# A graph network's gather loop on TensorE and VectorE: loop bodies of four steps in place of eight, with four one-hot buffers

## The chip, the cores and the metric

The program runs on one NeuronCore of a Trainium2 chip. The metric is the device time of one execution in microseconds (us), shown as the median of three. The engines are called as the profile calls them: PE (TensorE's matrix multiplications; PEld is its weight loads, and PEldq and PEq its sequencer), DVE (VectorE), ACT (ScalarE), POOL (GpSimd), SP (SyncE). A trailing q (DVEq, SPq) is that engine's sequencer: register operations, loads into registers, branches, waits.

## The reference

Two layers on 6250 nodes of width 512 and 100,000 edges, sorted by their destination. The change touches layer 0 alone.

```python
h = jnp.maximum(_layernorm(x, axis=-1), 0.0)
# layer 0
agg = jax.ops.segment_sum(h[src], dst, num_segments=N)
deg = jax.ops.segment_sum(jnp.ones_like(dst, jnp.float32), dst, num_segments=N)
mean_nb = agg / jnp.maximum(deg, 1.0)[:, None]
z = jax.nn.relu(mean_nb @ W_l.T + b_l + h @ W_r.T)
x = x + batch_norm(z)
# layer 1: attention over the same edges, again a sum per destination, a norm and a residual
```

## The kernel before

Layer 0's sum over edges is done by matrix products with one-hot matrices. Destinations are cut into 49 windows of 128 nodes (WINDOWS), edges into 391 groups of 256 (GROUPS, two tiles of 128). A group whose edges straddle two windows is used twice, so there are 440 steps (STEPS), some 9 to a window, each one pair of window and group.

The function `aggregate` holds the loop. For each group POOL issues two indirect DMAs that gather 256 rows of h, high and low half side by side, into one of U = 8 places of `rows` (line 822). SP takes note of each landing (line 831) and counts `ready` up; from a table `last_t`, which says how far the count `ps_made` of finished steps must have come, it then frees the place that lies four groups back (lines 833 to 835). For each step DVE compares the edges' destinations with a row of lane numbers, which gives two 128 x 128 one-hot matrices in `hot` (`one_hot`, line 879). PE multiplies them with the rows into `pss` (line 992, four products of 512 columns) and with ones into `psc` (line 994, the degrees) and counts `ps_made` up.

PE's loop (line 980) has a body of U = 8 steps, written out. Each step loads four numbers of its table `use_t` into registers (`load_values`, line 1005), branches on whether it opens a window (line 986), waits for `hot_made` (line 989) and for `ready`, and issues its products. Where a window opens, PE first multiplies an earlier window by the weights (`multiply`, 24 products, line 964) and transposes the next one (`turn`, lines 952 and 955). That code stands in the body once for each step, behind branches.

DVE's loop (line 927) also has a body of eight steps: one `one_hot`, and then `close_before` for the step that lies BEHIND = 3 back. If that step opened a window (branch of line 910), DVE waits until PE has finished the step before it, takes the degree's reciprocal (`degree`, lines 885 and 887), then takes the low halves of what PE has turned (`low_parts`, lines 891 and 892) and writes an older window's result (`flush`, lines 898 to 906). This code, too, stands in the body once per step.

`hot` has U = 8 places. `ps_made` starts at U, so that `one_hot` of step s, which waits for `ps_made` of s + 1, may run when step s - 8 is finished. Constants of U in DVE's waits and in `last_t` follow from this start. POOL's gathers are written out in full; SP has a loop of eight groups.

Of the kernel before, what the change touches and what calls it, by code (L numbers as in the profile page):

```python
# [20 lines left out]
F16 = mybir.dt.float16  # L21
# [3 lines left out]
ds = bass.ds  # L25

P = 128
# [4 lines left out]
def build(nc, x, src, dst, W_l, b_l, W_r, gamma0, beta0, Wq, Wk, Wv, gamma1, beta1, out):  # L32
# [7 lines left out]
    G = 2  # L40
    GE = G * P
    GROUPS = -(-E // GE)
    U = 8
    H = 2
    ITERS = -(-(GROUPS + WINDOWS - 1) // U)
    STEPS = ITERS * U
# [16 lines left out]
    def sb(ctx, name, shape, dt=F32):  # L63
        return ctx.enter_context(nc.sbuf_tensor(name, shape, dt))
# [12 lines left out]
    with life:  # L77
# [17 lines left out]
        last_t = sb(early, "last_t", [1, TS], I16)  # L95
# [18 lines left out]
        def prepare(w_l16, w_r16, bias, unscale):  # L114
# [3 lines left out]
            with ExitStack() as ctx:  # L118
# [20 lines left out]
                step = sb(ctx, "step", [P, TS])  # L139
# [17 lines left out]
                ps_g = pb(ctx, "ps_g", [P, 512])  # L157
# [14 lines left out]
                def _(block):  # L172
# [104 lines left out]
                    def _(dve):  # L277
                        done = [0]

                        def then(ins):  # L280
                            done[0] += 1
                            ins.then_inc(chain, 1)
                            dve.wait_ge(chain, done[0])
# [29 lines left out]
                        for k in range(3):  # L313
# [6 lines left out]
                        then(nc.vector.tensor_scalar(slot_i[:, :], slot_i[:, :], U - 1, None, ALU.bitwise_and))  # L320
                        then(nc.vector.tensor_scalar(use_t[:, 3::4], slot_i[:, :], float(G * 2 * D), None, ALU.mult))
                        dve.wait_ge(summed_g, 1)
                        then(nc.vector.scalar_tensor_tensor(last_t[:, 0:GROUPS], step[0:1, 0:GROUPS], float(U + 1), ps_g[0:1, 0:GROUPS],
                                                            ALU.add, ALU.add))
                        for k in range(2):
                            dve.wait_ge(w_in[k], 16)
# [452 lines left out]
        def aggregate(w_l16, w_r16, bias, S1, S2):  # L779
# [5 lines left out]

            with ExitStack() as ctx:
                rows = sb(ctx, "rows", [P, U * G * 2 * D], F16)
                hot = sb(ctx, "hot", [P, U, G, P], F16)
                ones16 = sb(ctx, "ones16", [P, 2], F16)
                ident16 = sb(ctx, "ident16", [P, P], F16)  # L790
                rd = sb(ctx, "rd", [P, 1])
# [17 lines left out]
                BEHIND = 3  # L809
# [5 lines left out]
                def _(block):  # L815
# [9 lines left out]
                    @block.sync  # L825
                    def _(sp):
                        LAG = U // 2

                        def pass_on(n, i, u, release=True):
                            sp.wait_ge(rows_in[u], 16 * G * (i + 1))  # L830
                            sp.sem_inc(ready, 1)
                            if release:
                                last = sp.value_load(last_t[0:1, ds(n - LAG, 1)], min_val=1, max_val=U + STEPS)
                                sp.wait_ge(ps_made, last)
                                sp.sem_inc(free, 1)  # L835

                        for u in range(U):
                            pass_on(u, 0, u, u >= LAG)
                        with sp.Fori(1, GROUPS // U) as i:
                            for u in range(U):  # L840
                                pass_on(i * U + u, i, u)
                        for n in range(GROUPS // U * U, GROUPS):
                            pass_on(n, n // U, n % U)
# [23 lines left out]
                    @block.vector  # L867
                    def _(dve):
                        nc.vector.memset(ones16[:, :], 1.0).then_inc(const, 1)
                        nc.vector.memset(S1[:, :], 0.0).then_inc(zeroed, 1)  # L870
                        nc.vector.memset(S2[:, :], 0.0).then_inc(zeroed, 1)
                        dve.wait_ge(zeroed, 2)
                        dve.sem_inc(taken, 1)
                        dve.sem_inc(low, 1)

                        def one_hot(i, u):
                            s = i * U + u
                            dve.wait_ge(ps_made, s + 1)
                            nc.vector.tensor_tensor(hot[:, u, :, :], lane[:, :].unsqueeze(1).to_broadcast([P, G, P]),  # L879
                                                    rel_t[:, ds(s * G, G)].unsqueeze(2).to_broadcast([P, G, P]),  # L880
                                                    ALU.is_equal).then_inc(hot_made, 1)

                        def degree(w, par):
                            dve.wait_ge(averaged, w + 2)
                            nc.vector.tensor_scalar(rd[:, :], psc[:, ds(par, 1)], 1.0, None, ALU.max).then_inc(counted, 1)
                            dve.wait_ge(counted, w + 1)
                            nc.vector.reciprocal(rd[:, :], rd[:, :]).then_inc(rd_ready, 1)

                        def low_parts(w):
                            dve.wait_ge(high, w + 1)  # L890
                            nc.vector.tensor_tensor(mT[:, 1, :], ps_m0[:, :], mT[:, 0, :], ALU.subtract)  # L891
                            nc.vector.tensor_tensor(hT[:, 1, :], ps_h0[:, :], hT[:, 0, :], ALU.subtract).then_inc(low, 1)

                        def flush(w, n=P):
                            base = w * IN_FLUSH
                            to, kept = sums[:, ds(w * WIDTH, D)], sums[0:n, ds(w * WIDTH, D)]
                            dve.wait_ge(products, w + 2)
                            nc.vector.scalar_tensor_tensor(pre[:, :], ps_z[:, :], 2.0 ** -15, bias[:, :], ALU.mult, ALU.add).then_inc(flushing, 1)
                            dve.wait_ge(flushing, base + 1)
                            dve.sem_inc(taken, 1)  # L900
                            nc.vector.tensor_scalar(to, pre[:, :], 0.0, None, ALU.max).then_inc(flushing, 1)
                            dve.wait_ge(flushing, base + 2)
                            nc.vector.tensor_tensor(S1[0:n, :], S1[0:n, :], kept, ALU.add).then_inc(flushing, 1)
                            nc.vector.tensor_tensor(sq[0:n, :], kept, kept, ALU.mult).then_inc(flushing, 1)
                            dve.wait_ge(flushing, base + 4)
                            nc.vector.tensor_tensor(S2[0:n, :], S2[0:n, :], sq[0:n, :], ALU.add).then_inc(flushing, 1)

                        def close_before(s):
                            [new] = load_values(mybir.EngineType.DVE, past_t[0], s, 1, 1)
                            with dve.If(new):  # L910
                                w = dve.value_load(back_t[0][0:1, ds(s, 1)], min_val=0, max_val=WINDOWS - 1)
                                [par] = load_values(mybir.EngineType.DVE, par_t, s - 1, 1, D)
                                dve.wait_ge(ps_made, s + U)
                                alone(dve)
                                degree(w, par)
                                [second] = load_values(mybir.EngineType.DVE, past_t[1], s, 1, 1)
                                with dve.If(second):
                                    low_parts(dve.value_load(back_t[1][0:1, ds(s, 1)], min_val=0, max_val=WINDOWS - 1))
                                [third] = load_values(mybir.EngineType.DVE, past_t[2], s, 1, 1)
                                with dve.If(third):  # L920
                                    flush(dve.value_load(back_t[2][0:1, ds(s, 1)], min_val=0, max_val=WINDOWS - 1))

                        for u in range(U):
                            one_hot(0, u)
                            if u > BEHIND:
                                close_before(u - BEHIND)
                        with dve.Fori(1, ITERS) as i:
                            for u in range(U):
                                one_hot(i, u)
                                close_before(i * U + u - BEHIND)  # L930
                        for s in range(STEPS - BEHIND, STEPS):
                            close_before(s)
                        dve.wait_ge(ps_made, U + STEPS)
                        degree(WINDOWS - 1, (WINDOWS - 1) % 2 * D)
                        low_parts(WINDOWS - 2)
                        flush(WINDOWS - 3)
                        low_parts(WINDOWS - 1)
                        flush(WINDOWS - 2)
                        flush(WINDOWS - 1, LAST)

                    @block.tensor
                    def _(pe):
                        pe.sem_inc(ps_made, U)
                        pe.sem_inc(products, 1)
                        pe.wait_ge(const, 2)

# [30 lines left out]
                            nc.tensor.matmul(pss[:, ds(par, D)], zero[0:1, 0:P], zero[0:1, :], start=True, stop=False, skip_group_check=True)  # L977
                            nc.tensor.matmul(psc[:, ds(par, 2)], zero[0:1, 0:P], zero[0:1, 0:2], start=True, stop=False, skip_group_check=True)

                        with pe.Fori(0, ITERS) as i:  # L980
                            for u in range(U):
                                s = i * U + u
                                par, new, need, ring = load_values(mybir.EngineType.PE, use_t, s * 4, 4, (U - 1) * G * 2 * D)
                                par = nc.s_assert_within(par, 0, D, skip_runtime_bounds_check_because="0 or D by how the tables are made")
                                need = nc.s_assert_within(need, 1, GROUPS)
# [519 lines left out]
```

## Time and profile before

| | |
|---|---|
| median of 3 runs (lowest to highest) | 4018.3 us (4014.36 to 4018.95) |
| profiled execution, its own time | 4018.98 us |
| its span, first to last instruction | 4017.2 us |
| gather loop of layer 0, from its first product to its last step | 191.1 to 1738.8 us |
| layer 0's tail and norm | to about 1860 us |
| the second layer | to the end |

The page's head gives each engine's busy time, and its slices show where in the span an engine works. A busy share says little in the gather loop, since the sequencers' own work (register loads, branches) counts as idle; what an engine waits for there is read from the spacing of its instructions in the timeline, beside the sequencer's own records in the view of a source line. Where several things are needed before an instruction, the view of waits names the last one whose semaphore came, even if the engine's own sequencer got there later.

### The profile page before, as it was taken

The page shows a single profiled execution, that of the slowest core. Times are in us where ns is not written, and L with a number is a line of the kernel's source. Part 1 is how long each engine was busy: PE and PEld are TensorE (multiplying, and loading weights), DVE is VectorE, ACT ScalarE, POOL GpSimd, SP SyncE. Part 2 cuts the span into 40 slices and gives each one's busy share as a digit, 9 for nine tenths or more (in the row PEclk, how much of TensorE's full clock was granted, in tenths as well). Part 3 has the DMA queues.
Part 4 walks back from the last instruction along what each step waited for, and adds up shares of the span by engine and source line. Part 5 has one row for each costly group of instructions (what it writes and reads, how often), then busy time and mean ns, then how long its engine had stood idle before and what let it go on. Part 6 is the DMA issues. An engine that isn't in the chain of part 4 may idle for free. (4 is left out here: it accounts for less than half of the span.)

```text
span 4017.2 us, 65002 instructions
## 1 busy us (share of the span) xinstructions
PE 3130.1 (78%) x12049; PEld 1576.7 (39%) x12050; DVE 2501.3 (62%) x4630; ACT 1693.0 (42%) x6315; POOL 1859.3 (46%) x1831
## 2 busy tenths in 40 slices
PE   2077777777777777758999899999999999999750
PEld 1022332222233222226888544444444444444310
DVE  6612222222222222235555699999999999999999
ACT  2500000000000000012222499999999999999520
POOL 1164445445444455401111355555555555555456
PEclk7556666666667666679999899999999999999875
DMA  3664444444444444413444588887887888888437
GB/s 113 218 174 127 127 129 136 136 132 136 133 127 127 132 139 135 134 36 134 153 144 149 205 272 277 279 277 270 279 281 267 277 281 272 274 279 281 134 111 215
DMA packets 256798, 753.25 MB, mean 188 GB/s; under 512 B 46419, under 2 KB 47203, under 8 KB 256454
## 3 DMA queue, kind: packets, MB, share of 16 engines
q0 software_dynamic: 189664, 615.80, 48.2%
q1 hardware_dynamic: 59802, 122.00, 9.4%
q10 hardware_dynamic: 7020, 12.80, 0.8%
q14 instruction: 301, 2.47, 0.2%
q8 instruction: 11, 0.18, 0.0%
HBM read 725.16 MB, written 77.83 MB: 200 GB/s over the span
## 5 line engine op out<-in xcount | busy, mean ns | idle before, releaser
L822 POOL DMA_INDIRECT rows<-h_d,nat_t x782 | 760.5, 972 | 917.7 <-SPq L835 566.3
L1156 POOL DMA_INDIRECT kv<-kv_d,src_t x880 | 876.7, 996 | 634.5 <-PE psw L1302 464.8
L1178 ACT ACTIVATE kv<-kv,wgt 128x64 f32<-128x64 f32 x4400 | 1096.9, 334 | 0.0
L992 PE MATMUL pss<-rows,hot 128*128 x1760 | 711.4, 534 | 348.0 <-DVE hot L879 131.1
L1299 PE MATMUL psa<-kv,hot 128*128 128x512 f32 x1760 | 863.4, 613 | 29.2 <-ACT kv L1178 27.9
L853 ACT CAST mT<-ps_m 128x512 f16<-128x512 f32 x49 | 28.7, 585 | 1465.6 <-PE ps_m L955 1465.6
L1208 DVE TENSOR_TENSOR kv<-kv,ps_q 128x1024 f32<-128x1024 f32 x440 | 534.5, 1215 | 32.6 <-PE ps_q L1283 23.8
L1221 DVE TENSOR_REDUCE score<-kv 128x16 f32<-128x1024 f32 x440 | 532.9, 1211 | 0.0
L879 DVE TENSOR_TENSOR hot<-lane,rel_t 128x256 f16<-128x256 f32 x440 | 187.5, 427 | 521.6 <-issue 327.8
L1299 PEld LDWEIGHTS psa<-kv,hot 128*128 128x128 f32 x1760 | 303.3, 189 | 396.6 <-issue 388.1
L1283 PE MATMUL ps_q<-sums,hotT 128*128 x1760 | 454.1, 381 | 0.1
L992 PEld LDWEIGHTS pss<-rows,hot 128*128 128x128 f16 x1760 | 157.3, 109 | 620.5 <-issue 585.1
L891 DVE TENSOR_TENSOR mT<-ps_m,mT 128x512 f16<-128x512 f32 x49 | 33.9, 692 | 478.3 <-ACT hT L854 478.3
L1302 PE MATMUL psw<-parts,hot 128*128 128x16 f32 x880 | 302.0, 415 | 0.0
L964 PE MATMUL ps_z<-w_r,hT 128*128 128x512 f16 x588 | 230.8, 574 | 86.8 <-issue 80.4
L462 POOL TENSOR_TENSOR x_sb<-x_sb,C_bc 128x512 f32<-128x512 f32 x49 | 63.7, 1302 | 460.5 <-DMA x_sb<-in_x 460.5
L1302 PEld LDWEIGHTS psw<-parts,hot 128*128 128x128 f32 x880 | 167.5, 190 | 211.0 <-issue 211.0
L1214 DVE TENSOR_TENSOR kv<-kv,wgt 128x384 f32<-128x384 f32 x440 | 242.4, 551 | 0.3 <-ACT wgt L1171 0.3
L628 PE MATMUL ps_o<-w_hi,hT_hi 128*128 128x512 f32 x588 | 236.2, 402 | 0.0
L628 PE MATMUL ps_o<-w_lo,hT_hi 128*128 128x512 f32 x588 | 234.9, 400 | 0.0
L628 PE MATMUL ps_o<-w_hi,hT_lo 128*128 128x512 f32 x588 | 231.1, 393 | 0.0
L1283 PEld LDWEIGHTS ps_q<-sums,hotT 128*128 128x128 f16 x1760 | 172.7, 98 | 110.3 <-issue 2.2
(212 smaller groups left out, 3672.0 us busy)
## 6 DMA issues: line engine op xcount, KB each, us to landing
kv_d<-o_sb SPq DMA_DIRECT2D x49, 512.0 KB, 2.9
kv<-kv_d,src_t POOLq DMA_INDIRECT x880, 5.3
h_d<-sums SPq DMA_DIRECT2D x49, 256.0 KB, 2.2
x_d<-x_sb SPq DMA_DIRECT2D x49, 256.0 KB, 3.2
h_d<-h SPq DMA_DIRECT2D x49, 256.0 KB, 3.3
h1b<-h_d SPq DMA_DIRECT2D x49, 256.0 KB, 2.7
x1b<-x_d SPq DMA_DIRECT2D x49, 256.0 KB, 3.8
rows<-h_d,nat_t POOLq DMA_INDIRECT x782, 3.8
```

What stands on the lines that cost most here:

```text
L628: last = nc.tensor.matmul(ps_o[par][k][:, :], a, b[:, k, c, :], start=(c == 0 and j == 0), stop=(c == KC - 1 and j == 2))
L822: pool.indirect_dma_start(at_ring(n % U, g), None, h0_d[0:N, :], bass.IndirectOffsetOnAxis(nat_t[:, n * G + g:n * G + g + 1], 0)).then_inc ...
L964: last = nc.tensor.matmul(ps_z[:, :], given[:, part, c * P:(c + 1) * P], weights[:, of, c, :], start=(k == c == part == of == 0), stop=(k ...
L992: nc.tensor.matmul(pss[:, ds(par, D)], hot[:, u, g, :], rows[:, ds(ring + (g * 2 + part) * D, D)], start=False, stop=(g == G - 1 and part ...
L1156: pool.indirect_dma_start(kv[:, u, g, :], None, kv_d[0:N, :], bass.IndirectOffsetOnAxis(src_t[:, m:m + 1], 0), bounds_check=limit, oob_is_ ...
L1178: last = nc.scalar.mul(v, v, wgt[:, u, g * HEADS + h:g * HEADS + h + 1])
L1208: nc.vector.tensor_tensor(k, k, ps_q[u % 2][:, :].rearrange("p (g d) -> p g d", g=G), ALU.mult).then_inc(multiplied, 1)
L1214: nc.vector.tensor_tensor(v, v, w.unsqueeze(3).to_broadcast([P, G, HEADS - HA, DH]), ALU.mult)
L1221: nc.vector.tensor_reduce(score[:, u, :].rearrange("p (g h) -> p g h", g=G), kv[:, u, :, 0:D].rearrange("p g (h d) -> p g h d", h=HEADS), ...
L1283: last = nc.tensor.matmul(ps_q[u % 2][:, g * D:(g + 1) * D], hotT[:, u % 2, g * P:(g + 1) * P], slots[:, ds(col * 2 + k * D, D)], start=(k ...
L1299: nc.tensor.matmul(pss[:, ds(par, D)], hot[:, u, g, :].bitcast(F32), kv[:, u, g, D:2 * D], start=False, stop=(g == G - 1), skip_group_chec ...
L1302: last = nc.tensor.matmul(psc[:, 0:2 * HEADS], hot[:, u, g, :], parts[:, u % 4, g, :, :].rearrange("p t h -> p (t h)"), start=False, stop= ...
```

## The change

PE's and DVE's loops are given a constant of their own, HU = 4: their bodies hold four steps, and they run over STEPS / 4 = 110 rounds where they ran over 55. DVE's first round, which stands ahead of its loop, is four steps too. `hot` has four places in place of eight, `ps_made` starts at 4, and every constant that followed from that start goes with it (DVE's waits, `last_t`). `rows` keeps its eight places, and POOL, SP and ACT keep their loops.

```diff
-    U = 8
+    U, HU = 8, 4
...
-                        then(nc.vector.scalar_tensor_tensor(last_t[:, 0:GROUPS], step[0:1, 0:GROUPS], float(U + 1), ps_g[0:1, 0:GROUPS],
+                        then(nc.vector.scalar_tensor_tensor(last_t[:, 0:GROUPS], step[0:1, 0:GROUPS], float(HU + 1), ps_g[0:1, 0:GROUPS],
...
-                hot = sb(ctx, "hot", [P, U, G, P], F16)
+                hot = sb(ctx, "hot", [P, HU, G, P], F16)
...
                         def one_hot(i, u):
-                            s = i * U + u
+                            s = i * HU + u
                             dve.wait_ge(ps_made, s + 1)
...
-                                dve.wait_ge(ps_made, s + U)
+                                dve.wait_ge(ps_made, s + HU)
...
-                        for u in range(U):
+                        for u in range(HU):
                             one_hot(0, u)
                             if u > BEHIND:
                                 close_before(u - BEHIND)
-                        with dve.Fori(1, ITERS) as i:
-                            for u in range(U):
+                        with dve.Fori(1, STEPS // HU) as i:
+                            for u in range(HU):
                                 one_hot(i, u)
-                                close_before(i * U + u - BEHIND)
+                                close_before(i * HU + u - BEHIND)
...
-                        dve.wait_ge(ps_made, U + STEPS)
+                        dve.wait_ge(ps_made, HU + STEPS)
...
-                        pe.sem_inc(ps_made, U)
+                        pe.sem_inc(ps_made, HU)
...
-                        with pe.Fori(0, ITERS) as i:
-                            for u in range(U):
-                                s = i * U + u
+                        with pe.Fori(0, STEPS // HU) as i:
+                            for u in range(HU):
+                                s = i * HU + u
```

## Rows read from the trace of the kernel before

**Rows 1.** The page: its first line.

```profile
span 4017.2 us, 65002 instructions
```

**Rows 2.** Stages: from:to, length, busy us (instructions) by engine, PEclk, DMA, GB/s.

```profile
190.00:1740.00 1550.00, 1117.06 (x4402) 459.37 (x4403) 399.02 (x852) 78.72 (x142) 755.67 (x778) 0.67 0.47 133
```

**Rows 3.** Waits of the loop's stretch: engine and tile, releaser, us, times, longest.

```profile
POOL rows L822 <- SPq L835: 566.3, 128, 12.9
...
PE pss L992 <- DVE hot L879: 131.1, 121, 1.9
```

**Rows 4.** PE's timeline, steps 165, 167, 168: start, us, line, [idle before <-releaser].

```profile
768.01 1.03 PE L992 MATMUL pss<-rows,hot 128*128 x2 [0.63 <-SPq L831]
...
773.11 1.03 PE L992 MATMUL pss<-rows,hot 128*128 x2 [0.63 <-SPq L831]
...
776.03 1.03 PE L992 MATMUL pss<-rows,hot 128*128 x2 [1.01 <-DVE hot L879]
```

**Rows 5.** Sequencer records of PE: line, times, ns min/median/max, first and last start.

```profile
L1005 PEldq TENSOR_LOAD <-use_t x440: 983/988/1175, 184.0 to 1736.9; - x147
...
L980 PEldq FUSED_REGOPS  x55: 68/68/78, 183.8 to 1711.0; - x55
...
L980 PEldq COMPARE_BRANCH  x55: 76/208/223, 211.5 to 1739.4; - x55
```

**Rows 6.** PE's timeline, steps 170 to 172 and 174: a window opens within the body.

```profile
782.33 4.17 PE L964 MATMUL ps_z<-w_r,hT 128*128 128x512 f16 x12 [1.84 <-issue]
...
790.35 0.60 PE L992 MATMUL pss<-rows,hot 128*128 x2
...
791.57 0.60 PE L992 MATMUL pss<-rows,hot 128*128 x2 [0.15 <-SPq L831]
...
794.12 0.60 PE L992 MATMUL pss<-rows,hot 128*128 x2 [1.49 <-issue]
...
799.22 1.03 PE L992 MATMUL pss<-rows,hot 128*128 x2 [1.49 <-issue]
```

**Rows 7.** PE's timeline, steps 215 and 216: the body's end behind an opening.

```profile
950.58 0.60 PE L992 MATMUL pss<-rows,hot 128*128 x2
...
952.24 0.60 PE L992 MATMUL pss<-rows,hot 128*128 x2 [0.59 <-SPq L831]
```

**Rows 8.** DVE's timeline around the opening of rows 6.

```profile
770.73 0.43 DVE L879 TENSOR_TENSOR hot<-lane,rel_t 128x256 f16<-128x256 f32 x1 [4.29 <-PE psc L994]
774.19 0.42 DVE L879 TENSOR_TENSOR hot<-lane,rel_t 128x256 f16<-128x256 f32 x1 [3.03 <-issue]
...
780.83 0.16 DVE L885 TENSOR_SCALAR rd<-psc 128x1 f32 x1 [1.67 <-PE psc L994]
...
796.20 0.85 DVE L879 TENSOR_TENSOR hot<-lane,rel_t 128x256 f16<-128x256 f32 x2
```

**Rows 9.** Sequencer records of DVE's loop edge between 766 and 771 us.

```profile
L927 DVEq COMPARE_BRANCH  x1: 56/56/56, 766.7 to 766.7; - x1
L927 DVEq FUSED_REGOPS  x1: 63/63/63, 770.5 to 770.5; - x1
```

**Rows 10.** Instruction queue: packets, MB; first 190 to 1740 us, then 1860 to 3900.

```profile
q14 instruction: 277, 2.27, 0.5%
...
q14 instruction: 16, 0.13, 0.0%
```

**Rows 11.** PE's steps 192 and 193, and DVE's one-hots for them.

```profile
864.17 1.03 PE L992 MATMUL pss<-rows,hot 128*128 x2 [1.19 <-DVE hot L879]
...
867.01 1.03 PE L992 MATMUL pss<-rows,hot 128*128 x2 [0.93 <-DVE hot L879]
...
863.59 0.42 DVE L879 TENSOR_TENSOR hot<-lane,rel_t 128x256 f16<-128x256 f32 x1 [3.39 <-PE psc L994]
866.37 0.48 DVE L879 TENSOR_TENSOR hot<-lane,rel_t 128x256 f16<-128x256 f32 x1 [2.35 <-PE psc L994]
```

**Rows 12.** PE's timeline, an earlier opening: the weights' first twelve products.

```profile
717.87 5.30 PE L964 MATMUL ps_z<-w_r,hT 128*128 128x512 f16 x12 [2.08 <-issue]
```

More of the change, by code:

```diff
@@ L832, in pass_on @@
                             if release:
-                                last = sp.value_load(last_t[0:1, ds(n - LAG, 1)], min_val=1, max_val=U + STEPS)
+                                last = sp.value_load(last_t[0:1, ds(n - LAG, 1)], min_val=1, max_val=HU + STEPS)
                                 sp.wait_ge(ps_made, last)
```

## The prediction

> **What bounds the kernel now.** The change touches only the gather loop, so the first view is the one by stages: it takes 1550 of 4017.2 us, and in it no engine is busy throughout, PE for 1117 us and POOL for 756 [rows 1, 2]. Next, the waits of that stretch [rows 3]. POOL, which gathers, stands still for 566 us because SP frees no place, so the gather isn't the limit. PE's largest named wait is for DVE's one-hot matrices, 131 us in 121 waits. Taken at its word, that would make DVE worth looking at; the timeline says otherwise. Within a window PE starts a step every 2.55 us: 768.01 to 773.11 is two steps [rows 4]. The spacing is the same while the array runs faster: 791.57 to 794.12 is 2.55 us too, with an idle time of 1.49 us where the slow steps have 0.63 [rows 6, 4]. A period that depends neither on the array's speed nor on whether SP, DVE or "issue" is named is PE's sequencer's own: each step loads its four table values, for 988 ns [rows 5], branches, waits and issues six products, one after the other. The named releaser is only the semaphore that came last before the sequencer got there. So the loop is bound by PE's instruction stream, and whatever is added to it once a round is paid in full.
>
> Where a window opens, PE takes about 10 us more (782.33 to 790.35, and what lies around it [rows 6]); that code is the same after the change, 48 times.
>
> **Part 1: PE's loop has 110 rounds for 55.** Between step 167 and step 168 the body ends, and the spacing is 776.03 - 773.11 = 2.92 us, against 2.55: 0.37 us for the edge [rows 4]. The sequencer's records show what it is: the compare-and-branch of 208 ns and a register operation of 68 ns, 55 of each [rows 5], and the time that each takes to be read. Edges that follow an opening have the same price, by 952.24 - 950.58 = 1.66 us against 791.57 - 790.35 = 1.22 us: 0.44 us [rows 7, 6]. Between these I take 0.38, near the row from the middle of a window, since most edges lie there, only one step in nine being the first behind an opening. The change adds 55 edges: 55 x 0.38 = **+20.9 us**; the ends are 55 x 0.37 = 20.4 and 55 x 0.44 = 24.2. Nothing hides it: the edge is in the stream that sets the pace, and I find no edge in the trace that cost nothing.
>
> The branch is the part that the Trainium skill prices otherwise: Advanced Engine Details and Errata, Control Flow Timing, gives about 108 ns for compare-and-branch. The rows have 208 on PE (56 on DVE [rows 9]). By the page's figure the sum would be 55 x 0.10 = 5.5 us lower, an estimate; the measured duration decides.
>
> **Part 2: DVE's body gets short.** DVE's edge is no such trifle. Its branch back stands at 766.7 us and the next instruction, a register operation, at 770.5: 3.8 us in which nothing runs [rows 9]; the one-hot behind it starts at 770.73 and the next at 774.19, again with 3.03 us idle, "issue" [rows 8]. Elsewhere one-hots follow each other every 0.8 us. The instruction queue fits: 277 packets of 2.27 MB / 277 = 8.2 KB in this stretch, five for each of its 54 rounds, while the second layer's loop, whose bodies on DVE are much shorter, runs with 16 in 2040 us [rows 10]. I read this as DVE fetching its body anew in every round and waiting for it twice: (3.8 + 3.0) x 54 is some 360 us over the loop, an estimate from these two rows.
>
> The Trainium skill says why: Runtime: NRT & Kernel Launch, Instruction fetch mechanics, describes blocks of 256 instructions of which an engine holds two (PE more), and a fetch where a branch leads outside. By that rule a body of half the length, if it lies within two blocks, fetches nothing, and rival B below can't happen; the trace agrees so far that DVE stalls at its edge and PE, for all its longer body, doesn't. The same section calls control flow expensive and advises writing loops out in full, which speaks against this change; what that costs here is the 0.37 us of part 1.
>
> How much of DVE's stalls is on PE's path? Little, since DVE runs ahead. It shows only where a window is closed at the very end of the body, so that the stall comes right behind the long `flush`: the one-hot of step 192 starts at 863.59 and ends at 864.01, PE's step at 864.17; step 193 has 866.37 to 866.85, and PE at 867.01, 2.84 us after the step before [rows 11], that is 0.28 late. From step 48 (350.93 us) to step 409 (1634.80 us) I find six such pairs, late by 2.3 us in all (the worst step by 0.88). If short bodies fetch nothing, these **-2.3 us** come back; if they fetch still, 0, or worse (rival B).
>
> **Part 3: four places for one-hots.** `one_hot` of step t now waits until step t - 4 is finished. In the middle of a window it then runs about 1 us after that end and takes 0.43, while PE needs step t three periods later: some 6 us to spare. The tight place is behind an opening at step s. DVE makes the one-hots up to s + 3 before it turns to `close_before(s)`; it did so before as well, as BEHIND is 3. With four places the one for s + 3 must wait for the end of step s - 1, which is what `close_before(s)` waits for anyway, so `degree` comes about 1.5 us later: at some 782.3 in place of 780.83 [rows 8]. Behind DVE's wait there queue only `low_parts` and `flush`, which need PE's `turn` some 8 us later. The one-hot of s + 4 comes when `flush` ends, at 796.20 [rows 8]; PE needs it at 799.22 [rows 6], and its place (step s) was left at about 791.2. So 3 us remain, as before. I book 0; if a one-hot came late by all of these, at most 1 us for a window, 48 us in all. SP's `last_t` and PE's start value move together, so frees and landings keep their order; POOL's, SP's and ACT's queues are not passed by anything that moves.
>
> **The sum.** 20.9 - 2.3 = 18.6 us on the profiled execution's own 4018.98 us gives 4037.6; that execution lies 0.7 above the median of 4018.3, so the forecast for a median is **4037 us**. What follows the loop moves as a whole.
>
> **The rivals.** *A, faster: the late one-hots are the bound.* If the 131 us that the waits view lays on DVE [rows 3] were true waiting, caused by DVE's estimated 360 us of fetching, the short body would return them: 4019 + 21 - 131 = 3909 us. It would decide wherever DVE's lead over PE is less than a stall of 3 to 4 us. Against it: the period is 2.55 us under either label [rows 4, 6], and the measured lateness is 2.3 us. 0.04.
>
> *B, much slower: DVE's body still fetches in every round.* Half the body, twice the rounds: a round of four steps would cost 4 x 0.8 plus stalls of 3.8 and 3.0 us [rows 9, 8], 10.0 us. DVE is tied up for 15.4 us at each opening (780.83 to 796.20 [rows 8]), and nine one-hots would take 22.5 us more: 37.9 us for a window that now takes 1550 / 49 = 31.6, so 6.3 us in each of 48 windows, 302 us: 4321 us. It needs a body that doesn't stay after being halved; against it speaks the second layer's quiet queue [rows 10]. 0.05.
>
> *C, no change:* the edges cost as booked, but openings get shorter. Their first twelve products took 4.17 us in one window and 5.30 in another [rows 6, 12], by where in an opening PE's granted clock rises from 1.2 to 2.4 GHz, which it does behind each stretch of dense products (the mean is 0.67 [rows 2]). With other periods, this falls elsewhere in each opening. If each opening falls anywhere within such a 1.13 us, 48 of them give 1.13 / sqrt(12) x sqrt(48) = 2.3 us, and the later products as much again: I estimate 5 us of chance either way; to stay within 8 us of now, the mean would have to fall by 0.22 us or more in every opening. 0.09.
>
> *D, four places are too few:* up to +48 us beyond the forecast, 4085 us; it decides if DVE comes out of `flush` more than 3 us later than now. 0.03.
>
> **How the numbers follow.** Forecast 0.79, the rivals 0.04, 0.05, 0.09 and 0.03. A difference of 0.2%, 8 us, is about what a measurement of this kernel tells from none. Slower: 0.79 + 0.05 + 0.03 = 0.87; within 0.2%: 0.09; faster: 0.04. The range: +20.4 to +24.2 for the edges, 0 to -2.3 for lateness, 5 either way for the clock's phase and up to 4 for the spread of medians (4014.36 to 4018.95): 4025 to 4050. It holds the forecast and leaves A, B, D and part of C outside.
>
> **What would show it.** Right: after the change the steps keep 2.55 us, every fourth one has 2.92 to 2.95, line 980 has 110 branches, DVE's branch of line 927 is followed by its next instruction within 0.3 us, the instruction queue falls to some tens of packets in the loop, POOL's wait for SP grows by about 20 us, and nothing behind the loop is longer. Wrong: steps of PE that end with the one-hot (a lead of 0.15 us) outside rare cases mean B or D; steps shorter than 2.5 us mean A; a fourth step as short as the others means that the edge's price was read wrongly.

## The result and the profile after

The changed kernel takes 4047.38 us (median of four, 4045.14 to 4048.56), the one before 4018.62 us (median of four, 4014.36 to 4021.83): a ratio of 1.0072, with a 95% interval of 1.0054 to 1.0089. It is slower by 28.8 us, more than the 8 us that can be told from no change. The profiled execution took 4048.56 us against 4018.98, and its span, from the first to the last instruction, grew by 4046.7 - 4017.2 = 29.5 us [rows 1]; this is the difference that the rows below have to explain.

The page's first line:

```profile
span 4046.7 us, 65186 instructions
```

The stage of the loop, which now ends 25 us later (columns as in [rows 2]):

```profile
190.00:1765.00 1575.00, 1118.39 (x4404) 459.64 (x4403) 399.25 (x856) 78.86 (x142) 765.47 (x779) 0.69 0.46 130
```

PE has 1118.39 us of products for 1117.06 and DVE 399.25 us for 399.02 [rows 2]. The work is the same; the loop only takes longer over it.

The sequencers' records of the two loop lines (times, ns min/median/max, first and last start), for [rows 5] and [rows 9]:

```profile
L980 PEldq FUSED_REGOPS  x110: 68/68/73, 185.0 to 1754.1; - x110
...
L980 PEldq COMPARE_BRANCH  x110: 76/208/236, 201.7 to 1764.5; - x110
...
L927 DVEq COMPARE_BRANCH  x109: 50/56/63, 204.2 to 1756.0; - x109
```

PE's timeline inside one window, steps 189 to 196 of 440 (start, us, line, idle time before and its releaser), for [rows 4] and [rows 11]:

```profile
867.21 0.69 PE L992 MATMUL pss<-rows,hot 128*128 x2 [0.18 <-SPq L831]
...
869.92 0.60 PE L992 MATMUL pss<-rows,hot 128*128 x2 [1.57 <-issue]
...
872.48 1.03 PE L992 MATMUL pss<-rows,hot 128*128 x2 [1.49 <-DVE hot L879]
...
875.44 1.03 PE L992 MATMUL pss<-rows,hot 128*128 x2 [1.05 <-DVE hot L879]
...
878.01 1.03 PE L992 MATMUL pss<-rows,hot 128*128 x2 [0.65 <-DVE hot L879]
...
880.58 1.03 PE L992 MATMUL pss<-rows,hot 128*128 x2 [0.65 <-DVE hot L879]
...
883.14 1.03 PE L992 MATMUL pss<-rows,hot 128*128 x2 [0.65 <-DVE hot L879]
...
886.09 1.03 PE L992 MATMUL pss<-rows,hot 128*128 x2 [1.03 <-DVE hot L879]
```

Read the differences of the first column. Steps 192 to 195 follow each other by 2.57, 2.57 and 2.56 us. The body ends before 192 and before 196: 875.44 - 872.48 = 2.96 and 886.09 - 883.14 = 2.95 us, so an edge costs 0.39. And 869.92 - 867.21 = 2.71 us, though nothing ends there: that is the step from the body's second to its third, and it comes back below.

DVE's part went as planned. This is its one-hot for step 196, in the timeline:

```profile
877.51 0.43 DVE L879 TENSOR_TENSOR hot<-lane,rel_t 128x256 f16<-128x256 f32 x1 [2.54 <-PE psc L994]
```

It is done at 877.94, 8 us before PE takes it at 886.09. Over the whole loop DVE is never less than 3.4 us ahead, where before it was 0.16 us ahead in the pairs of [rows 11]. The instruction queues in the same stretch as in [rows 10] (packets, MB, share):

```profile
q14 instruction: 10, 0.08, 0.0%
...
q8 instruction: 2, 0.03, 0.0%
```

277 packets have become 10, and the instruction behind DVE's branch, 3.8 us late in [rows 9], follows within 0.28 us.

The waits of the loop (us, times, longest), for [rows 3]:

```profile
DVE hot L879 <- PE psc L994: 632.9, 298, 6.8
POOL rows L822 <- SPq L835: 612.0, 235, 12.9
...
PE pss L992 <- DVE hot L879: 271.9, 291, 1.9
...
DVE hot L879 <- issue: 35.6, 69, 0.9
```

PE's wait "for DVE" has doubled, from 131.1 to 271.9 us, while PE waited for DVE not once. With four places a one-hot can't be made early, so DVE's semaphore is now mostly the last of those that a step needs, and the sequencer's idle time gets its name.

Where the 29.5 us are, by the starts of PE's instructions in both traces:

| stretch | before | after | difference |
|---|---|---|---|
| before the loop's first product | 191.1 | 192.1 | +0.9 |
| steps within windows | 898.3 | 917.8 | +19.5 |
| first step behind an opening (48, and the first window's) | 67.1 | 70.2 | +3.1 |
| openings (48) | 582.3 | 583.8 | +1.5 |
| last step to the last product of line 964 | 28.8 | 31.9 | +3.1 |
| the rest of the program | | | +1.4 |

The loop itself has +24.1 us.

### The profile page after: what moved, and what is told of

Its sections match the earlier page's. It is cut to its first block and busy times, and to the rows that moved or that the text cites. A ratio compares the mean times of both kernels' runs of the same rounds, so it can differ in the third digit from the quotient of the medians.

```text
span 4046.7 us, 65186 instructions
## 1 busy us (share of the span) xinstructions
PE 3136.9 (78%) x12049; PEld 1581.0 (39%) x12050; DVE 2500.2 (62%) x4630; ACT 1693.6 (42%) x6315; POOL 1869.3 (46%) x1831
## 5 line engine op out<-in xcount | busy, mean ns | idle before, releaser
L822 POOL DMA_INDIRECT rows<-h_d,nat_t x782 | 769.4, 984 | 932.2 <-SPq L835 612.0
L992 PE MATMUL pss<-rows,hot 128*128 x1760 | 712.6, 533 | 369.6 <-DVE hot L879 271.9
```

The costliest lines, as they stand in the source:

```text
L822: pool.indirect_dma_start(at_ring(n % U, g), None, h0_d[0:N, :], bass.IndirectOffsetOnAxis(nat_t[:, n * G + g:n * G + g + 1], 0)).then_inc ...
L992: nc.tensor.matmul(pss[:, ds(par, D)], hot[:, u, g, :], rows[:, ds(ring + (g * 2 + part) * D, D)], start=False, stop=(g == G - 1 and part ...
```

## Experiments

The theory (T): PE's instruction stream sets the loop's pace, and every round of PE's loop costs one edge of 0.39 us (the expectations book 0.45, with 0.07 for the late step of a round); the length of DVE's body and the number of places cost nothing. Its rivals: the four places, DVE's loop edges, or a wait for DVE. The three sizes were first given names of their own, PU for PE's body, DU for DVE's and HU for the places.

### The three parts apart

```diff
-    U, HU = 8, 4
+    U, HU, PU, DU = 8, 4, 8, 4
...
-                        with pe.Fori(0, STEPS // HU) as i:
-                            for u in range(HU):
-                                s = i * HU + u
+                        with pe.Fori(0, STEPS // PU) as i:
+                            for u in range(PU):
+                                s = i * PU + u
...
-                                        nc.tensor.matmul(pss[:, ds(par, D)], hot[:, u, g, :], rows[:, ds(ring + (g * 2 + part) * D, D)],
+                                        nc.tensor.matmul(pss[:, ds(par, D)], hot[:, u % HU, g, :], rows[:, ds(ring + (g * 2 + part) * D, D)],
```

This is **PE's body of eight, DVE's of four, four places**; DVE's loop is edited likewise.

> DVE's part and the four places without PE's part: PE's body has eight steps again (55 rounds), DVE's four, `hot` four places. Theory T, that PE's rounds are the price (0.38 us for the edge and some 0.07 us in the second step of a round, 55 rounds more): this kernel pays nothing and wins the 2.3 us of late one-hots, 4016 us, steps of 2.55 us and 55 branches of the loop on PE. Rival P, that the four places are the price: some 4045 us, as the change. Rival S, that DVE's short rounds are the price: some 4045 us as well.

Measured: 4015.11 us (4013.88 to 4017.55), ratio 0.9993 (0.9984 to 1.0002). The sequencers' branches of both loops:

```profile
L980 PEldq COMPARE_BRANCH  x55: 76/208/223, 211.8 to 1736.2; - x55
...
L927 DVEq COMPARE_BRANCH  x109: 50/56/63, 203.5 to 1728.1; - x109
```

Its waits, PE's for DVE:

```profile
PE pss L992 <- DVE hot L879: 256.9, 292, 1.9
```

DVE has its 109 edges and the four places, and "waits for DVE" stand at 256.9 us, about as in the changed kernel; yet the time is that of before. By themselves, then, DVE's rounds and the four places cost nothing, and the loss hangs on PE's part of the change. The loop, 1544.0 us, is 3.7 us shorter than before.

**PE's body of four, DVE's of eight, four places:**

```diff
+    U, HU, PU, DU = 8, 4, 4, 8
```

> PE's part and the four places without DVE's part: PE's body has four steps (110 rounds), DVE's eight, `hot` four places. Theory T: 55 x 0.45 = 25 us more than before, and 0 to 6 us for late one-hots, as DVE's stalls of 3.8 and 3.0 us are back with a shorter lead: 4043 to 4050 us. Rival P: 4045 us too. Rival S: 4019 us.

Measured: 4048.97 us (4048.06 to 4052.63), ratio 1.0076 (1.0062 to 1.0090). PE's branch:

```profile
L980 PEldq COMPARE_BRANCH  x110: 76/208/236, 201.0 to 1768.9; - x110
```

DVE's instruction queue in 190 to 1740 us:

```profile
q14 instruction: 275, 2.25, 0.5%
```

110 rounds bring the whole loss back. DVE's long body brings back the 275 packets, the stalls at its edge and six pairs of late one-hots, and the median moves by 1.6 us. In the traces the loop is 6.0 us longer than in the changed kernel (2.9 within windows, 3.1 in the openings) and the tail behind it 3.0 us shorter, so the 1.6 are what is left of the two. Even 6 us are little: DVE's fetching lies almost wholly beside PE's work.

**Four places alone**, both bodies of eight:

```diff
+    U, HU, PU, DU = 8, 4, 8, 8
```

> The four places alone: both bodies have eight steps, `hot` has four places. Theory T: 4019 to 4024 us, the upper end if DVE's stalls make one-hots late with the shorter lead. Rival P: 4045 us. Rival S: 4019 us.

Measured: 4021.27 us (4018.06 to 4022.9), ratio 1.0007 (0.9998 to 1.0016). Four places cost nothing that can be told from no change.

### More sizes of PE's body

If a round costs 0.39 us, fewer rounds than 55 must gain. Bodies of ten and five divide 440 steps; DVE gets a body of five and five places.

```diff
+    U, HU, PU, DU = 8, 5, 10, 5
```

> The other way round: PE's body has ten steps (44 rounds, 11 fewer than before), DVE's five, `hot` five places. Theory T: 11 x 0.45 = 5 us less, and 2.3 us of late one-hots: 4011 us, faster than both kernels. If the length of PE's body has a price of its own (a fetch of its code in each round, as DVE has), some 3 us for each of 44 rounds: 4150 us.

Measured: 4011.11 us (4009.71 to 4013.54), ratio 0.9984 (0.9975 to 0.9993). PE's branch:

```profile
L980 PEldq COMPARE_BRANCH  x44: 76/208/218, 219.9 to 1731.7; - x44
```

The queue that carries PE's code (the run with twenty steps, below, shows which that is), in 190 to 1740 us:

```profile
q8 instruction: 5, 0.08, 0.0%
```

44 rounds are 4.0 us better than 55 (4015.11, with DVE's body short in both), and 11 x 0.39 = 4.3.

```diff
+    U, HU, PU, DU = 8, 5, 5, 5
```

> The price of a round by itself, with all else as in the kernel whose PE has a body of ten steps and DVE of five with five places (4011.11 us): PE's body has five steps, 88 rounds for 44. Theory T: 44 x 0.45 = 20 us more, 4031 us, every fifth step some 0.39 us longer. Were it not the rounds but the bodies' fit to each other (both of one length), this would stand near the changed kernel, 4047 us, or near the one with ten steps, 4011 us.

Measured: 4035.14 us (4032.72 to 4037.22), ratio 1.0040 (1.0026 to 1.0054). This is near neither 4047 nor 4011 us, so the fit of the two bodies to each other isn't the cause. 44 rounds more than in the run before cost 24.0 us, 0.55 a round, where 0.45 was expected: 4 us too many. Within windows the loss is 14.7 us for 32 more such edges, 0.46 each; the openings are longer by 7.9 us, of which edges account for 2.7. So part of the excess lies with the steps, as in the changed kernel, and some 5 us in the openings. There the clock's rise falls differently in each kernel, as between [rows 6] and [rows 12]: the 46 stretches of 24 products of line 964 take 347.1 us at a mean granted clock of 0.70, for 342.5 us at 0.72 with ten steps. That is 4.6 of the 5 us.

The next two ask how far this goes: T says that longer bodies go on gaining, the rival (called F in the expectations) that PE, too, will have to fetch its code in every round.

```diff
+    U, HU, PU, DU = 8, 5, 20, 5
```

> The same with a body of twenty steps on PE, 22 rounds for 44. Theory T alone: 22 x 0.45 = 10 us less, 4001 us, and a quiet instruction queue. Rival F, that PE has room for its code up to a length between ten and twenty steps, and fetches beyond it as DVE does: stalls of some 3 us, one or more a round, 22 x 3 = 66 us or more, 4077 us and up, with hundreds of packets in the instruction queue during the loop.

Measured: 4156.8 us (4154.33 to 4167.95), ratio 1.0344 (1.0327 to 1.0361). PE's branch:

```profile
L980 PEldq COMPARE_BRANCH  x22: 83/4544/5214, 249.0 to 1884.4; - x22
```

The instruction queues over the whole loop, 190 to 1885 us:

```profile
q8 instruction: 262, 4.29, 1.0%
...
q14 instruction: 10, 0.08, 0.0%
```

PE's timeline across an edge, steps 138 to 140:

```profile
711.46 1.03 PE L992 MATMUL pss<-rows,hot 128*128 x2 [0.68 <-DVE hot L879]
...
714.27 1.03 PE L992 MATMUL pss<-rows,hot 128*128 x2 [0.89 <-DVE hot L879]
...
721.84 1.03 PE L992 MATMUL pss<-rows,hot 128*128 x2 [5.65 <-issue]
```

The branch itself now lasts 4.5 us instead of 0.2, and the step across the edge 721.84 - 714.27 = 7.57. It is PE's own instruction queue, q8, that moves: 262 packets of 4.29 MB / 262 = 16.4 KB, twelve for each of the 22 rounds. That makes 195 KB for a body of twenty steps, an estimate that takes a round to fetch its body once, and about 98 KB for one of ten. The body of ten moved only five packets in its whole loop, none behind its first edge. Steps also get longer inside the body (714.27 - 711.46 = 2.81 us; they alternate between 2.59 and about 2.8), while blocks come in.

The Trainium skill, Runtime: NRT & Kernel Launch, Instruction fetch mechanics, gives PE 128 KiB for instructions, other engines 32, refilled in blocks of 16 KiB. The rows on PE agree: 98 KB stays, 195 KB doesn't, and a packet has 16.4 KB. On DVE the size agrees: eight steps were fetched with 277 x 8.2 KB / 54 = 42 KB a round [rows 10], and half of that, four steps, stays. Its packets have 8.2 KB, not 16; whether two of them make a block, no run here shows. That section of the Trainium skill also says that kernels prefer to be unrolled in full. No run here does that, since each of these bodies still branches back; among such bodies, longer gained up to ten steps and lost at twenty and forty.

```diff
+    U, HU, PU, DU = 8, 5, 40, 5
```

> A body of forty steps on PE, 11 rounds, a look only. Theory T alone: 33 x 0.45 = 15 us less than with ten steps, 3996 us. Rival F: at least what the body of twenty steps costs, and the packets of the instruction queue in proportion to steps, not to rounds.

Measured in one run: 4106.55 us. PE's branch:

```profile
L980 PEldq COMPARE_BRANCH  x11: 76/4157/4820, 320.2 to 1827.2; - x11
```

The queue of PE's code over the whole loop, 190 to 1830 us:

```profile
q8 instruction: 240, 3.93, 0.9%
```

It fetches nearly as much, 240 packets for 262, in proportion to the steps, as F says; but it is 50 us faster than the median with twenty steps (61 us between the two traces), which F as written had not expected. The long edges are half as many: with twenty steps a step across the edge takes 7.4 us on the mean, 4.4 more than the usual 2.96, and 11 of these less are 49 us. The sum isn't exact: the fourth step of a round is long as well (3.85 us on the mean with twenty steps, 3.92 with forty), and with forty three more steps are (3.0 to 3.4 us). Once the code doesn't stay, it is again mostly the edges that count, as far as one run shows it.

### The step that is held up

In the changed kernel about half of the body's third steps come 0.1 to 0.15 us late (2.71 us above), always before the same instruction, a register operation of line 994 in the second step. PE waits for no engine there. A guess was that this hangs on where the loop's code lies. Instructions without effect, ahead of the loop, move it:

```diff
+                        for _ in range(60):
+                            alone(pe)
```

`alone` counts up a semaphore that nobody waits for. These 60 stand at the end of PE's preparations.

> The changed kernel with 60 semaphore increments on PE in an earlier stage where PE waits, so that PE's loop lies 60 instructions further on in its code; nothing else differs. In the changed kernel every second or third round has a step (the one that ends at the body's third step) of 2.65 to 2.72 us for 2.57, always held up before the same instruction, 0.15 us each. Theory G, that this is the crossing of a border between blocks of 16 KB of PE's code: the border moves into code that is branched over, no step is held up, 4 to 6 us less than the change. Rival H, that it comes with the round, in its second step wherever the code lies: the steps stay as they are, and the time that of the change.

Measured: 4042.26 us (4039.95 to 4044.42), ratio 1.0064 (1.0051 to 1.0078). The loop takes 1561.6 us in place of 1571.8, though it begins at 198.8 us in place of 192.1, since 60 increments at that place cost 6.7 us. The unmoved change, run beside it:

> The changed kernel once more, beside the one with the moved code: 4047 us.

Measured: 4047.73 us (4045.23 to 4049.58), ratio 1.0078 (1.0064 to 1.0092), its loop 1572.5 us. The same 60 increments were then put where PE waits some 14 us for the scaled weights:

> The changed kernel with the code of PE's loop moved by 60 instructions, which now run while PE waits for ACT's scaled weights. The move alone: 10 us less in the loop and nothing lost ahead of it, 4037 us.

Measured: 4032.13 us (4030.83 to 4038.12), ratio 1.0040 (1.0026 to 1.0054): 15.6 us less than the unmoved change, where 10 were expected. The expected 10 are there: the loop takes 1562.4 us, 10.1 less than in the unmoved run. The rest is not the late step: the loop begins at 188.7 us, 2.6 earlier than in that run, from a cause that stays open, and the tail is 29.0 us, as before the change, in place of 31.9. PE's timeline, steps 192 to 196 (its lines stand two lower):

```profile
867.26 1.03 PE L994 MATMUL pss<-rows,hot 128*128 x2 [1.05 <-DVE hot L881]
...
869.81 1.03 PE L994 MATMUL pss<-rows,hot 128*128 x2 [0.63 <-DVE hot L881]
...
872.36 1.03 PE L994 MATMUL pss<-rows,hot 128*128 x2 [0.63 <-DVE hot L881]
...
874.90 1.03 PE L994 MATMUL pss<-rows,hot 128*128 x2 [0.63 <-DVE hot L881]
...
877.83 1.03 PE L994 MATMUL pss<-rows,hot 128*128 x2 [1.01 <-DVE hot L881]
```

Every step takes 2.55 us, the third too, and the edge 2.93: its price of 0.38 us stays. So the late third step is a matter of where PE's code lies, and the edge is not. That a border between two blocks of code lies at that instruction is an inference, since addresses are not in the trace. Two things stay open: why only about half the rounds were late, and why the ordinary steps fell from 2.57 to 2.55 us as well.

The best body with the best place: ten steps, five places, and 20 increments at that waiting place.

```diff
+    U, HU, PU, DU = 8, 5, 10, 5
...
+                        for _ in range(20):
+                            alone(pe)
```

> The best so far (PE ten steps, DVE five, five places: 4011.1 us) with 20 semaphore increments on PE while it waits some 14 us for ACT's scaled weights, so that its loop's code lies 20 instructions further on and no border of 16 KB falls on code that runs in every step. Theory G: 35 second steps 0.05 us shorter and the other steps up to 0.01 us: 2 to 5 us less, 4006 to 4009 us. Rival H: 4011 us.

Measured: 4002.64 us (3999.28 to 4003.12), ratio 0.9961 (0.9947 to 0.9974). It beats both kernels, by 0.4% and 1.1%, and is 3.4 us below the lowest time expected. The page's first line:

```profile
span 4000.8 us, 65075 instructions
```

PE's branch (two lines lower in this kernel):

```profile
L982 PEldq COMPARE_BRANCH  x44: 76/208/218, 217.7 to 1719.5; - x44
```

The loop takes 1528.3 us, 11.5 less than with the body of ten unmoved. About 5 us of that lie in the openings, 4.0 of them in the stretches of line 964 (338.5 us for 342.5, at a mean granted clock of 0.73 for 0.72).

With both kernels moved, four steps and ten differ by 4032.13 - 4002.64 = 29.5 us in 66 rounds, 0.45 a round, so the price of a round isn't an effect of the code's place. The kernel before was not moved, so what it would gain by that stays open. Against it the moved change is 15 us slower, the unmoved one 31.

## Why the prediction was right, and where its sum was short

**What bounds the loop: right.** The reading that "the loop is bound by PE's instruction stream, and whatever is added to it once a round is paid in full" is what three runs show: 110 rounds with DVE's body long or short give 4048.97 and 4047.73, 55 rounds with DVE's short 4015.11.

**Part 1, the edges: right in kind and size.** 0.38 us were booked and 0.39 measured within windows (2.96 - 2.57; behind an opening 1.66 - 1.26 = 0.40), so 55 x 0.39 = 21.4 us for 20.9. The 0.44 that was the upper end came from a step of 1.22 us; the median behind an opening is 1.26. The records named for the edge leave out one more of line 980, an operation of 32 ns; with the branch's 208 and the 68 they make 0.31 us, and the rest of the 0.39 has no record. The branch has 208 ns after as before; so the lower sum by the figure of the Trainium skill (Advanced Engine Details and Errata, Control Flow Timing) doesn't come about.

**Part 2, DVE's short body: right.** Next to nothing is fetched, the stalls are gone, and the 2.3 us of late one-hots come back. That the rest of DVE's stalls lay beside PE's work is shown by the run with DVE's body long.

**Part 3, four places: right.** Booked at 0; alone they cost +0.07%, with no change inside the interval. The lead behind an opening, worked out as 3 us, has 3.4 as its least; in the middle of a window it is 8 us where 6 were worked out.

**What the sum lacked.** It came to +18.6 us; the loop took +24.1 and the program +29.5. Two terms were missing or put at nothing. The first is the late third step: its mean is 2.635 us in 85 rounds, against 2.614 us in 41 before, so above 2.57 us there are 5.5 us where there were 1.8: about **+4 us**. It was there in the trace of before, in some rounds; the sum priced a round by its edge alone and did not ask whether each step within the body costs the same. The moved kernels show that it belongs to the code's place (its mean there is 2.57 us). With it the loop's sum is 21.4 + 3.7 - 2.3 = 22.8 of the 24.1 measured. The second is the clock's phase, which the prediction named under rival C as a chance of 5 us either way, and which fell out badly in the tail. PE's timeline of the last window's products, after:

```profile
1788.07 5.28 PE L964 MATMUL ps_z<-w_r,hT 128*128 128x512 f16 x12 [3.23 <-DVEq L900]
1793.14 3.06 PE L964 MATMUL ps_z<-w_l,mT 128*128 128x512 f16 x12
```

The windows view of that stretch, after (columns as in [rows 2], PEclk third from the end):

```profile
1786.00:1797.00 11.00, 8.13 (x24) 2.93 (x24) 4.97 (x8) 0.00 (x0) 0.00 (x0) 0.69 0.00 0
```

And before, where the same products lie:

```profile
1761.00:1769.00 8.00, 5.34 (x24) 2.28 (x24) 4.68 (x9) 0.00 (x0) 0.00 (x0) 1.00 0.00 0
```

The same 24 products took 8.13 us at a mean granted clock of 0.69, and 5.34 at 1.00: **+2.8 us** of the tail's 3.1. The two stretches of 24 products ahead of these have the rest, 7.19 and 6.66 us before and 7.40 and 6.76 after; everything else in the tail takes 10.0 us in both. Which stretch meets the full clock differs between kernels: in the kernel moved at the waiting place, which has the same edges, the last one takes 8.09 us too, but the second only 5.34, and the tail is 29.0 us. "Nothing behind the loop is longer" was therefore wrong by 3 us. Both traces of the changed kernel have these 3 us (31.9 us each), while the one with PE's body of four and DVE's of eight, with as many rounds, has 29.0: they come from where the loop happens to end, not from a cost of the rounds.

Together, 18.6 booked, 0.5 more for the edges, 3.7 for the late step and 3.1 for the tail make 25.9 of the 29.5. For the other 3.6 (0.9 ahead of the loop, 1.3 in it, 1.4 behind the tail) no run shows a cause.

The median, 4047.4, lies in the range given, near its upper end, and partly by luck. The booked terms end at 4018.3 + 24.2 = 4042.5; the range reached further through the 5 us for the clock and the 4 for the spread of medians, and some of what filled these, the late step, isn't chance. (By its own terms the range is 4027 to 4052, not 4025 to 4050; the median lies in both.)

**The rivals.** A fell as argued: the 131 us were a label; they doubled while the lead grew. B fell, by 10 packets and no stall. C's own condition, openings that shorten by 0.22 us each, didn't come: they grew by 1.5 us in all, and six more edges lie in them, 2.3 us, so without these they shortened by 0.8 us in all, where C needs 10.6. D fell with the lead. What SP does went further than said: POOL's wait grew by 46 us, not 20, with no effect on the time.

## What to carry to other kernels

Where the period between steps stays the same whatever the array's speed and whatever releaser is named, an engine's instruction stream is the limit; price each round of its loop from a pair of spacings, across the edge and within the body, and look at every step of the body for one that is regularly longer. A loop body on such an engine should be as long as its code still stays with the engine, and no longer: here ten steps of about 98 KB by estimate, while twenty lost 3.4%. Where a few tenths of a per cent matter, try the loop's code at another place as well: here 60 instructions ahead of it took 10 of the loop's 24 us off again. A wait named after another engine is a cost only if that engine's result wasn't there long before; compare the two timelines before believing it.

## What the runs showed of the hardware that was not expected

- PE fetches its code anew in every round if the body is too long, in packets of 16.4 KB on a queue of its own (q8): ten steps, about 98 KB by estimate, stay, twenty steps, about 195 KB, do not, and the branch back then takes 4.5 us in place of 0.2. DVE does so at a much smaller body (42 KB a round for eight steps), with packets of 8.2 KB on q14.
- Moving a loop's code by 60 instructions without effect, and nothing else, shortened it from 1571.8 to 1561.6 or 1562.4 us, 0.6%. One place in the body delayed PE's sequencer by 0.1 to 0.15 us in about half the rounds.
- 60 semaphore increments on PE put the loop's start off by 6.7 us (198.8 for 192.1) at the end of PE's preparations; put where PE waits for another engine, they cost nothing (188.7).
